# A written order of a unit's tensor instructions, replaced by one worked out from costs

## The chip, the cores and the metric

The kernel runs on one core of one Trainium2 chip. The metric is the device time of one execution in microseconds (us).

## The reference

The program is a small hybrid network on x of shape 4 x 1024 x 256 in fp32: attention A with 16 heads of width 16 and a causal mask, a mixture of experts, attention B, and the mixture again. Only attention A is touched by the change:

```python
q = (x @ Wq.T).reshape(Bx, Tx, H, dk)          # H = 16, dk = 16
k = (x @ Wk.T).reshape(Bx, Tx, H, dk)
v = (x @ Wv.T).reshape(Bx, Tx, H, dk)
scores = jnp.einsum('bthd,bshd->bhts', q, k) / math.sqrt(dk)
scores = jnp.where(causal_mask, -inf, scores)
attn = jax.nn.softmax(scores, axis=-1)
out = jnp.einsum('bhts,bshd->bthd', attn, v)
```

## The kernel before

Attention A (`attend_a`) works on 16 units. A unit u is four heads of one of the four sequences. Its 1024 positions are cut into eight blocks of 128. Scores are made twice, both times from bf16 parts of queries and keys.

**By query (q items, `scores_by_query`, L577 and L580).** The scores of a block of queries against its keys go to one of three PSUM buffers (`p_sn`, `RING = 3`), with the mask of a diagonal block added by one more matmul. VectorE (DVE) takes the row maximum (L541, `maxima`). There are NI = 40 such items per unit, numbered k = 0 to 39: 28 are 512 columns wide (some hold two heads side by side), eight are 384 wide (k = 3, 4, 16, 17, 22, 23, 36, 37) and four are 256 wide (k = 0, 2, 20, 34). Item k waits until the maximum of item k - 3 has been taken (`sn_read`). Items run ahead of their unit: during unit u the items 10 to 39 of unit u + 1 are issued, then the items 0 to 9 of unit u + 2.

**By key (s steps, `scores_by_key`, L594).** The scores of a block of keys against its queries go to one of three other PSUM buffers (`p_st`). Three extra rows of the contraction subtract the maxima. ScalarE (ACT) takes the exponential into `Pt` (L514). There are NS = 39 steps per unit, i = 0 to 38. The steps of key blocks kb = 0, 1, ... 7 end ahead of i = 8, 16, 22, 27, 31, 35, 37 and 39. The steps 8 to 11 and 31 to 34 are 384 columns wide, 37 and 38 are 256 wide, and the rest are 512. Step i waits for the exponential of step i - 3 (`exp_done`). GpSimd then zeroes the diagonal block of each kb (L491).

**Values (`values_of_pair`, L609).** The weights of two key blocks kb and kb + 1 are multiplied with V in fp32. The pairs are called 0, 2, 4 and 6 here; pair 6 is done inside the next unit. They cover 15, 11, 7 and 3 blocks of 128 queries.

TensorE (PE) runs all three kinds in one program order, so an instruction that waits holds up everything behind it. That order is a string, `UNIT_ORDER` (L339), with `s`, `q` and the number of a pair of values, read once per unit by `step` (L628). SP's queue issues the loads of a unit: the three rows of maxima (`max_rows`, L441) once `mT` is there, a part of the experts' weights (`load_w1`), then the queries and keys of unit u + 2 (L105, L107) once all s steps of unit u - 1 are done (`st_done`), then V.

The maxima of a unit go through five small DVE instructions (L547 to L556), a transpose on PE (`maxima_by_row`, L586) issued just ahead of item k = 2 of the next unit's items, a copy to `mT` and three small DMAs. Step 0 of a unit waits for them (`m_in`). In the last unit but one, in which item k = 2 is not issued any more, `step` calls `maxima_by_row` itself.

ACT also copies the finished outputs out of PSUM (L501) and stores them (L505): half 1 of the unit before after step 14, half 0 after step 34.

Of the kernel before, what the change touches and what calls it, by code (L numbers as in the profile page):

```python
# [13 lines left out]
P = 128  # L14
# [7 lines left out]
HG = 4  # L22
U = B * H // HG
QB = S // P
# [45 lines left out]
def rotating(body):  # L70

    for u in range(U):
        body(u, u % 3)
# [37 lines left out]
def project_qkv(nc, mem, g, x_dram, qk_dram):  # L111
# [29 lines left out]
    with nc.Block(no_gpsimd_drain=True) as block:  # L141
# [155 lines left out]
        def _(pe):  # L297
# [12 lines left out]
            def step(c, s, first, last):  # L310
# [25 lines left out]
RING = 3  # L336


UNIT_ORDER = ("sqsqssqsq6qsqsqsqsqssqsqsqssqqsqsqsq0qsq"  # L339
              "sqsqsqsqssqssqqsqsqsqsq2qqsqsqssqqssqq4q"  # L340
              "ssq")


def st_steps():


    steps = []
    for kb in range(QB):
        for c in range(kb // 4, 2):
            a, b = max(kb * P, 512 * c), 512 * (c + 1)  # L350
            n = {4: 1, 3: 1, 2: 2, 1: 4}[(b - a) // P] if kb < 7 else 2
            steps += [(kb, h, n, a, b) for h in range(0, HG, n)]
    return steps
# [28 lines left out]
def attend_a(nc, mem, g, qk_dram, o_dram):  # L382
# [4 lines left out]
    NI = len(items)  # L387
    AHEAD = 10
    steps = st_steps()
    NS = len(steps)  # L390
    assert NI % RING == 1 and NS % RING == 0
    assert UNIT_ORDER.count("s") == NS and UNIT_ORDER.count("q") == NI
    ends = [max(i for i, st in enumerate(steps) if st[0] == kb) + 1 for kb in range(QB)]

    Kst, Qst, kq_in = g["Kst"], g["Qst"], g["kq_in"]
# [11 lines left out]
    def turned_maxima(s):  # L407
        return p_sn[0:MROWS * HG * QB, (s + MT_ITEM) % RING, :].bitcast(BF16)[:, 4 * P:5 * P]
# [8 lines left out]
    def is_first(u):  # L417
        return isinstance(u, int) and u == 0

    def weights(kb, h, q0, q1):  # L420


        first = [S * (kb % 3) - P * sum(range(kb % 3)) for kb in range(4)] + [S, S + 4 * P, 2 * S - P, 2 * S + P]
        at = first[kb] - P * kb
        return Pt[:, h, at + q0:at + q1]
# [5 lines left out]
    with nc.Block(no_gpsimd_drain=True) as block:  # L431
# [129 lines left out]
        @block.tensor  # L561
        def _(pe):
            def scores_by_query(u, s, k):

                segments, hs, w, place = items[k]
                if k == 0:
                    pe.wait_ge(kq_in, LOADS * (u + 1))
                if k >= RING or not is_first(u):
                    pe.wait_ge(sn_read, NI * u + k + 1 - RING)
                if k == MT_ITEM + RING and not is_first(u):  # L570
                    pe.wait_ge(mT_done, u)
                if k == MT_ITEM and not is_first(u):
                    maxima_by_row(u - 1, s)
                for h, qb, k0, kw, col in segments:
                    out = p_sn[:, (s + k) % RING, col:col + kw]
                    diagonal = k0 + kw == (qb + 1) * P
                    mm = pe.matmul(out, Qst[0:ROWS, s, h, qb * P:(qb + 1) * P], Kst[0:ROWS, s, h, k0:k0 + kw],  # L577
                                   start=True, stop=True, skip_group_check=True)
                    if diagonal:
                        mm = pe.matmul(p_sn[:, (s + k) % RING, col + kw - P:col + kw], g["identb"][:, :], g["maskb"][:, :],  # L580
                                       start=False, stop=True, skip_group_check=True)
                mm.then_inc(sn_done, 1)

            def maxima_by_row(u, s):
                pe.wait_ge(mp_done, u + 1)
                pe.transpose(turned_maxima(s), mpart[:, :, :, :].rearrange("p r h q -> p (r h q)"),  # L586
                             g["identb"][:, :]).then_inc(mr_done, 1)

            def scores_by_key(u, s, i):
                kb, h0, n, a, b = steps[i]  # L590
                if not (is_first(u) and i < RING):
                    pe.wait_ge(exp_done, NS * u + i + 1 - RING)
                for j in range(n):
                    mm = pe.matmul(p_st[:, i % RING, j * (b - a):(j + 1) * (b - a)],  # L594
                                   Kst[0:ROWS + MROWS, s, h0 + j, kb * P:(kb + 1) * P],
                                   Qst[0:ROWS + MROWS, s, h0 + j, a:b], start=True, stop=True, skip_group_check=True)
                mm.then_inc(st_done, 1)

            def values(u, s, kb, c):
                if c == kb // 4:  # L600
                    pe.wait_ge(mask_done, QB * u + kb + 1)
                if kb == 0 and c == 0:
                    pe.wait_ge(v_in, 16 * (u + 1))
                    if not is_first(u):
                        pe.wait_ge(o_copied[0], u)
                        pe.wait_ge(o_copied[1], u)
                a = max(kb * P - 512 * c, 0)
                for h in range(HG):
                    mm = pe.matmul(p_o[PAD * h:PAD * (h + 1), c, a:512], Vst[:, s, kb, PAD * h:PAD * (h + 1)],  # L609
                                   weights(kb, h, 512 * c + a, 512 * (c + 1)),  # L610
                                   start=(kb == 0), stop=(kb == 4 * c + 3))
                if c == 1:
                    mm.then_inc(pv_done, 1)

            def values_of_pair(u, s, kb):
                for k in (kb, kb + 1):
                    for c in range(kb // 4, 2):
                        values(u, s, k, c)

            for k in range(NI):
                scores_by_query(0, 0, k)
            for k in range(AHEAD):
                scores_by_query(1, 1, k)
            pe.wait_ge(ones_done, 1)

            def step(u, s):  # L628

                pe.wait_ge(m_in, 48 * (u + 1))  # L630
                i = done = 0
                left = U - 1 - u
                count = NI if left >= 2 else NI - AHEAD if left == 1 else 0
                for what in UNIT_ORDER:
                    if what == "s":
                        scores_by_key(u, s, i)
                        i += 1
                        if left == 1 and done == count and i == NS - 6:
                            maxima_by_row(u + 1, (s + 2) % 3)
                    elif what == "q":  # L640
                        k = AHEAD + done
                        if k < min(NI, AHEAD + count):
                            scores_by_query(u + 1, (s + 1) % 3, k)
                        elif done < count:
                            scores_by_query(u + 2, (s + 2) % 3, k - NI)
                        done = min(done + 1, count)
                    elif int(what) < QB - 2:
                        values_of_pair(u, s, int(what))
                    elif not is_first(u):
                        values_of_pair(u - 1, (s + 2) % 3, int(what))  # L650

            rotating(step)
            values_of_pair(U - 1, (U - 1) % 3, QB - 2)

# [1357 lines left out]
def program(nc, a, out):  # L2012
# [6 lines left out]
    with ExitStack() as whole:  # L2019
# [20 lines left out]
        with ExitStack() as heads:  # L2040
            early = Mem(nc, heads)
            g["Kst"] = early.sb("Kst", [P, 3, HG, S], BF16)
            g["Qst"] = early.sb("Qst", [P, 3, HG, S], BF16)
            phase(project_qkv, "a1_", a["x"], qk_dram)
            phase(attend_a, "a2_", qk_dram, o_dram)
# [58 lines left out]
```

## Time and profile before

| | us |
|---|---|
| three executions | 1840.7, 1830.27, 1836.56 (median 1836.56) |
| the profiled execution, its own time | 1840.7 |
| its span in the trace | 1839.0 |
| PE, DVE, ACT, POOL busy in it | 1686.0, 1292.1, 840.6, 785.7 |
| DVE reductions L541, x640 | 355.7 |
| ACT exponentials L514, x624 | 302.0 |

The span is what the engines' instructions cover, and the execution's own time is 1.7 us longer. Matmul records overlap, so PE's busy time is more than the time for which the array streams. L numbers are lines of the kernel. PEld is the weight load of PE, and an idle time ahead of it is where PE's program order stood still. In a timeline row the last bracket is the idle time of that engine just before, and what ended it; a row of several instructions joins a run of them without a gap.

### The profile page before, as it was taken

The numbers are of one execution on the slowest core, as the hardware profiler recorded it, in microseconds if no ns is written. First come the engines' busy times: TensorE is split into PE (matmuls) and PEld (weight loads), VectorE is DVE, ScalarE is ACT, GpSimd is POOL, SyncE is SP. The second block draws the span as 40 slices with busy tenths as digits, with TensorE's granted clock in tenths as the row PEclk, the third lists the DMA queues.
The fourth block names the chain that finished last, engine by engine and source line by source line (L and its number), as shares of the span: only waits on it lengthen the run. The fifth ranks groups of instructions, "written<-read, shape, count | busy, mean of one in ns | idle before, by whom it ended". The sixth has DMA issues, their size and how long they took to land. (4 is left out here: it accounts for less than half of the span.)

```text
span 1839.0 us, 29866 instructions
## 1 busy us (share of the span) xinstructions
PE 1686.0 (92%) x8300; PEld 964.3 (52%) x8301; DVE 1292.1 (70%) x2668; ACT 840.6 (46%) x1706; POOL 785.7 (43%) x771
## 2 busy tenths in 40 slices
PE   7989999999997885999999998799964999999998
PEld 3544444444442773666666665345442666666665
DVE  5559788888881766777777775368866777777765
ACT  3424776776776442333333332557553333333332
POOL 4341111111111232666666664225642566666664
PEclk9988999999999876999999999899965999999999
DMA  5753453453431854222222222301123222222222
GB/s 143 185 136 89 109 126 105 118 127 106 116 94 52 190 193 151 46 44 45 44 45 46 46 46 36 99 0 47 46 95 130 40 46 46 46 46 46 42 45 36
DMA packets 104682, 149.16 MB, mean 81 GB/s; under 512 B 18128, under 2 KB 86736, under 8 KB 101520
## 3 DMA queue, kind: packets, MB, share of 16 engines
q1 hardware_dynamic: 67718, 99.46, 20.2%
q0 software_dynamic: 31808, 37.32, 12.8%
q10 hardware_dynamic: 5066, 11.27, 1.8%
q8 instruction: 44, 0.72, 0.2%
q14 instruction: 46, 0.38, 0.1%
HBM read 82.54 MB, written 56.69 MB: 76 GB/s over the span
## 5 line engine op out<-in xcount | busy, mean ns | idle before, releaser
L541 DVE TENSOR_REDUCE a_mx<-a_p_sn 128x1 f32<-128x512 f32 (+3 forms) x640 | 355.7, 629 | 67.0 <-PE a_p_sn L577 52.6
L514 ACT ACTIVATE a_Pt<-a_p_st 128x512 f32<-128x512 f32 (+2 forms) x624 | 302.0, 592 | 154.0 <-PE a_p_st L594 153.8
L1295 ACT ACTIVATE e_y<-e_yb,wt 128x256 f32<-128x256 f32 x142 | 72.2, 508 | 506.5 <-DVE e_yb L1322 506.5
L1255 PE MATMUL e_p_y<-w,e_hT 128*128 x1136 | 270.2, 381 | 2.0 <-ACT e_hT L1289 2.0
L1234 PE MATMUL e_p_g<-values_then_w,e_tT 128*128 x568 | 269.9, 598 | 0.0
L1234 PE MATMUL e_p_l<-values_then_w,e_tT 128*128 x568 | 267.2, 593 | 0.0
L1255 PEld LDWEIGHTS e_p_y<-w,e_hT 128*128 128x128 f32 x1136 | 216.5, 191 | 92.1 <-issue 66.7
L577 PE MATMUL a_p_sn<-Kst,Qst 96*128 96x512 bf16 (+3 forms) x768 | 239.1, 340 | 10.6 <-PEq L141 7.4
L491 POOL TENSOR_SCALAR_AFFINE_SELECT a_Pt<-a_Pt 128x512 f32<-128x512 f32 x128 | 81.6, 637 | 374.7 <-ACT a_Pt L514 374.7
L594 PE MATMUL a_p_st<-Qst,Kst 99*128 99x512 bf16 (+3 forms) x768 | 211.8, 329 | 9.0 <-DMA Qst<-a_mT 4.7
L1143 POOL DMA_INDIRECT xs<-t_rows,token x142 | 140.8, 992 | 99.5 <-DVE token L1081 48.2
L1339 DVE TENSOR_TENSOR e_lin<-e_p_l,R 128x512 f32<-128x512 f32 x142 | 98.2, 692 | 115.1 <-PE e_p_l L1234 115.1
L1149 POOL DMA_INDIRECT wt<-pick_weights,pick x142 | 152.4, 1074 | 43.2 <-issue 43.2
L1335 DVE TENSOR_TENSOR e_glu<-e_p_g,R 128x512 f32<-128x512 f32 x142 | 98.2, 692 | 101.6 <-PE e_p_g L1234 89.3
L1206 POOL DMA_INDIRECT x_rows<-e_y,result x71 | 115.0, 1620 | 123.1 <-ACT e_y L1295 123.1
L1206 POOL DMA_INDIRECT out<-e_y,result x71 | 115.0, 1620 | 121.3 <-ACT e_y L1295 118.5
L609 PE MATMUL a_p_o<-a_Pt,a_Vst 128*32 128x512 f32 (+3 forms) x1536 | 138.3, 493 | 0.9 <-POOL a_Pt L491 0.8
L1234 PEld LDWEIGHTS e_p_g<-values_then_w,e_tT 128*128 128x128 f32 x568 | 98.1, 193 | 69.1 <-issue 69.0
L1234 PEld LDWEIGHTS e_p_l<-values_then_w,e_tT 128*128 128x128 f32 x568 | 97.1, 191 | 69.4 <-issue 69.4
L577 PEld LDWEIGHTS a_p_sn<-Kst,Qst 96*128 96x128 bf16 x768 | 75.7, 99 | 105.6 <-DVE a_mx L541 49.6
L1878 PE MATMUL b_p_s<-b_nT,b_gT 128*128 128x512 f32 x256 | 120.2, 618 | 2.8 <-ACT b_p_s L1550 2.8
L1244 PEld LDWEIGHTS e_p_h<-ident,e_hid 128*128 128x128 f32 x568 | 70.4, 140 | 79.3 <-issue 44.8
(207 smaller groups left out, 2498.4 us busy)
## 6 DMA issues: line engine op xcount, KB each, us to landing
qk_parts<-a_part SPq DMA_DIRECT2D x64, 192.0 KB, 2.9
a_Vst<-values_then_w SPq DMA_DIRECT2D x16, 512.0 KB, 18.4
o_rows<-a_OT ACTq DMA_DIRECT2D x32, 256.0 KB, 3.5
values_then_w<-in_mlp SPq DMA_DIRECT2D x16, 512.0 KB, 4.3
t_rows<-R SPq DMA_DIRECT2D x16, 512.0 KB, 3.0
R<-in_mlp_b SPq DMA_DIRECT2D x16, 512.0 KB, 7.7
Kst<-qk_parts SPq DMA_DIRECT2D x14, 384.0 KB
Qst<-qk_parts SPq DMA_DIRECT2D x14, 384.0 KB
```

The costliest lines, as they stand in the source:

```text
L514: act.activation(weights(kb, slice(h, h + n), a, b), p_st[:, i % RING, 0:n * (b - a)].rearrange("p (n w) -> p n w", n=n), ACT.Exp, scale=D ...
L541: dve.tensor_reduce(mx[:, hs[0]:hs[-1] + 1, place], p_sn[:, (s + k) % RING, 0:w * len(hs)].rearrange("p (h w) -> p h w", w=w), AX.X, ALU.m ...
L577: mm = pe.matmul(out, Qst[0:ROWS, s, h, qb * P:(qb + 1) * P], Kst[0:ROWS, s, h, k0:k0 + kw], start=True, stop=True, skip_group_check=True)
L594: mm = pe.matmul(p_st[:, i % RING, j * (b - a):(j + 1) * (b - a)], Kst[0:ROWS + MROWS, s, h0 + j, kb * P:(kb + 1) * P], Qst[0:ROWS + MROWS ...
L609: mm = pe.matmul(p_o[PAD * h:PAD * (h + 1), c, a:512], Vst[:, s, kb, PAD * h:PAD * (h + 1)], weights(kb, h, 512 * c + a, 512 * (c + 1)), s ...
L1143: pool.indirect_dma_start(out=g["xs"][:, j % 2, :], out_offset=None, in_=t_dram, in_offset=bass.IndirectOffsetOnAxis(ap=g["token"][:, j:j ...
L1149: pool.indirect_dma_start(out=g["wt"][:, j:j + 1], out_offset=None, in_=w_dram, in_offset=bass.IndirectOffsetOnAxis(ap=g["pick"][:, j:j + ...
L1206: pool.indirect_dma_start(out=acc, out_offset=bass.IndirectOffsetOnAxis(ap=g["result"][:, j:j + 1], axis=0), in_=y[:, j % 2, :], in_offset ...
L1234: mm = pe.matmul(bank[:, s, :], tT[:, s, k * P:(k + 1) * P], g["w1"][:, bass.ds(e, 1), k, cols].rearrange("p a n -> p (a n)"), start=(k == ...
L1255: mm = pe.matmul(p_y[:, s, 0:D], hT[:, s, k * P:(k + 1) * P], g["w2"][:, bass.ds(e, 1), k, :].rearrange("p a n -> p (a n)"), start=(k == 0 ...
L1335: dve.tensor_tensor(glu[:, s, :], p_g[:, s, :], bias(0), ALU.add).then_inc(g_read, 1)
L1878: mm = pe.matmul(p_s[:, j % 2, half, :], gT[:, k, q * P:(q + 1) * P], nT[:, b % 2, k, half * 512:(half + 1) * 512], start=(k == 0), stop=( ...
```

## The change

The string goes. In its place `attend_a` builds a list `work`: all 39 s steps in order, with a pair of values after the last step of key blocks 0, 2, 4 and 7. Each entry has a cost: SHARE = 4 per block of 128 columns of an s step, and 4 per block of 128 queries of a pair of values. After each entry of the list the q items are issued up to the share of the total cost that has been spent. The call of `maxima_by_row` in the last unit but one moves from "ahead of step NS - 6" to "as soon as that unit's count of q items is reached".

```diff
-UNIT_ORDER = ("sqsqssqsq6qsqsqsqsqssqsqsqssqqsqsqsq0qsq"
-              "sqsqsqsqssqssqqsqsqsqsq2qqsqsqssqqssqq4q"
-              "ssq")
...
+            SHARE = 4
+            after = {ends[0] - 1: 6, ends[2] - 1: 0, ends[4] - 1: 2, NS - 1: 4}
+            work = []
+            for i, (kb, h, n, a, b) in enumerate(steps):
+                work.append(("scores", i, SHARE * n * (b - a) // P))
+                if i in after:
+                    kb = after[i]
+                    cost = sum(HG * (4 - max(k - 4 * c, 0)) for k in (kb, kb + 1) for c in range(kb // 4, 2))
+                    work.append(("values", kb, cost))
+            total = sum(w[-1] for w in work)
...
-                i = done = 0
-                left = U - 1 - u
+                done = spent = 0
+                left = U - 1 - u if isinstance(u, int) else U
                 count = NI if left >= 2 else NI - AHEAD if left == 1 else 0
-                for what in UNIT_ORDER:
-                    if what == "s":
+                for kind, i, cost in work:
+                    if kind == "scores":
                         scores_by_key(u, s, i)
-                        i += 1
-                        if left == 1 and done == count and i == NS - 6:
-                            maxima_by_row(u + 1, (s + 2) % 3)
-                    elif what == "q":
+                    elif i < QB - 2:
+                        values_of_pair(u, s, i)
+                    elif not is_first(u):
+                        values_of_pair(u - 1, (s + 2) % 3, i)
+                    spent += cost
+                    while done < min(count, NI * spent // total):
                         k = AHEAD + done
-                        if k < min(NI, AHEAD + count):
+                        if k < NI:
                             scores_by_query(u + 1, (s + 1) % 3, k)
-                        elif done < count:
+                        else:
                             scores_by_query(u + 2, (s + 2) % 3, k - NI)
-                        done = min(done + 1, count)
-                    elif int(what) < QB - 2:
-                        values_of_pair(u, s, int(what))
-                    elif not is_first(u):
-                        values_of_pair(u - 1, (s + 2) % 3, int(what))
+                        done += 1
+                    if left == 1 and done == count:
+                        maxima_by_row(u + 1, (s + 2) % 3)
+                        left = 0
```

## Rows read from the trace of the kernel before

**Rows 1.** Windows of 27.5 us: busy time by engine, clock, DMA share, GB/s.
```profile
205.00:232.50 27.50, 25.74 (x204) 11.27 (x197) 20.52 (x40) 17.14 (x35) 4.46 (x7) 0.94 0.41 116
...
260.00:287.50 27.50, 27.40 (x231) 13.02 (x229) 23.44 (x47) 19.82 (x42) 5.10 (x8) 1.00 0.45 117
```

**Rows 2.** Waits in the attention phase, 150 to 595 us.
```profile
DVE a_mx L541 <- PE a_p_sn L577: 52.6, 39, 2.5
...
PEld a_p_st L594 <- ACT a_Pt L514: 40.2, 131, 0.8
...
PEld a_p_sn L577 <- DMA Qst<-qk_parts: 8.4, 9, 1.7
...
PEld a_p_st L594 <- DMA Qst<-a_mT: 5.6, 5, 2.0
```

**Rows 3.** Groups of instructions by shape, the same phase: busy, mean ns.
```profile
L514 ACT ACTIVATE a_Pt<-a_p_st 128x512 f32<-128x512 f32 x464 | 243.2, 631 | 87.4 <-PE a_p_st L594 87.2
...
L541 DVE TENSOR_REDUCE a_mx<-a_p_sn 128x1 f32<-128x512 f32 x360 | 224.1, 682 | 52.8 <-PE a_p_sn L577 52.6
...
L541 DVE TENSOR_REDUCE a_mx<-a_p_sn 128x1 f32<-128x384 f32 x118 | 59.7, 547 | 0.0
```

**Rows 4.** Timeline, 287 to 291 us: start us, us, engine, what, count [idle before].
```profile
287.15 1.72 ACT L514 ACTIVATE a_Pt<-a_p_st 128x384 f32<-128x384 f32 x4 [2.90 <-PE a_p_st L594]
...
288.16 1.84 SPq L441 DMA_DIRECT2D Qst<-a_mT  x3
...
288.75 0.59 ACT L501 COPY a_OT<-a_p_o 128x512 f32<-128x512 f32 x1
...
289.22 0.63 ACT L514 ACTIVATE a_Pt<-a_p_st 128x512 f32<-128x512 f32 x1
...
289.57 1.71 PE L609 MATMUL a_p_o<-a_Pt,a_Vst 128*32 128x512 f32 x16
```

**Rows 5.** Timeline, 291 to 304 us.
```profile
291.22 0.39 PE L577 MATMUL a_p_sn<-Kst,Qst 96*128 96x512 bf16 x1
...
291.65 10.65 DVE L541 TENSOR_REDUCE a_mx<-a_p_sn 128x1 f32<-128x512 f32 x19 [0.79 <-PE a_p_sn L577]
...
291.91 0.32 SPq L105 DMA_DIRECT2D Kst<-qk_parts  x1
...
293.99 0.86 PE L609 MATMUL a_p_o<-a_Pt,a_Vst 128*32 128x256 f32 x16
...
295.42 4.65 ACT L514 ACTIVATE a_Pt<-a_p_st 128x512 f32<-128x512 f32 x10 [0.56 <-PE a_p_st L594]
...
299.92 0.63 ACT L501 COPY a_OT<-a_p_o 128x512 f32<-128x512 f32 x1
...
300.95 3.43 PE L609 MATMUL a_p_o<-a_Pt,a_Vst 128*32 128x512 f32 x32
```

**Rows 6.** Timeline, 304 to 315 us.
```profile
304.30 0.10 PEld L577 LDWEIGHTS a_p_sn<-Kst,Qst 96*128 96x128 bf16 x1 [0.84 <-issue]
...
304.54 0.38 PE L594 MATMUL a_p_st<-Qst,Kst 99*128 99x512 bf16 x1
...
304.74 7.33 DVE L541 TENSOR_REDUCE a_mx<-a_p_sn 128x1 f32<-128x512 f32 x13 [2.44 <-PE a_p_sn L577]
...
304.75 0.38 PE L577 MATMUL a_p_sn<-Kst,Qst 96*128 96x512 bf16 x1
...
304.95 6.48 ACT L514 ACTIVATE a_Pt<-a_p_st 128x512 f32<-128x512 f32 x13 [2.86 <-PE a_p_st L594]
...
310.88 2.57 PE L609 MATMUL a_p_o<-a_Pt,a_Vst 128*32 128x256 f32 x32
...
312.97 0.19 DVE L556 TENSOR_TENSOR a_mpart<-a_mrest,a_mpart 128x32 bf16<-128x32 f32 x1
...
313.38 0.10 PEld L577 LDWEIGHTS a_p_sn<-Kst,Qst 96*128 96x128 bf16 x1 [0.84 <-DMA Qst<-qk_parts]
...
314.33 1.72 ACT L514 ACTIVATE a_Pt<-a_p_st 128x384 f32<-128x384 f32 x4 [2.90 <-PE a_p_st L594]
```

More of the change, by code:

```diff
@@ L391, in attend_a @@
     assert NI % RING == 1 and NS % RING == 0
-    assert UNIT_ORDER.count("s") == NS and UNIT_ORDER.count("q") == NI
     ends = [max(i for i, st in enumerate(steps) if st[0] == kb) + 1 for kb in range(QB)]
```

## The prediction

> **What bounds the kernel now.** I first read the busy time by stretches of time, to find the phase that the change touches and how even it is. `attend_a` runs from 124 us to 593 us of the 1839 us span. In an undisturbed window of 27.5 us PE is marked busy for 27.4 us, DVE for 23.4, ACT for 19.8, and the clock is 1.00 [rows 1]. PE looks full but is not, since matmul records overlap. The waits of the phase show it: PE's weight loads stand still for ACT 131 times and for DMA 14 times, while DVE waits 52.6 us for PE in 39 pieces [rows 2]. None of the three is the bound all the time. So the timeline of one unit is the view that decides.
>
> A unit repeats every 27.18 us (287.15 to 314.33) [rows 4, 6]. Its anchors are the four blocks of values, during which PE makes no scores, and DVE and ACT live on what their three PSUM buffers hold:
>
> - values 4 start at 289.57, the next q item at 291.22: 1.65 us, DVE idle 0.79 [rows 4, 5]
> - from 291.22 to values 0 at 300.95: 9.73 us, with values 6 at 293.99 inside. DVE runs without a gap from 291.65 (19 reductions, 10.65 us), ACT from 295.42 (10 exponentials, 4.65 us) up to the copy at 299.92 [rows 5]
> - values 0 until 304.30: 3.35 us, DVE idle 2.44, ACT 2.86 [rows 5, 6]
> - 304.30 to values 2 at 310.88: 6.58 us, DVE and ACT both 13 without a gap [rows 6]
> - values 2 until 313.38: 2.50 us, ACT then idle 2.90 [rows 6]
> - 313.38 to the next values 4 (289.57 + 27.18 = 316.75): 3.37 us.
>
> The rates: durations of neighbours overlap. The 19 reductions are 14 of 682 ns, four of 547 and one narrower, and took 10.65 us, so I take 0.60 us from start to start for 512 columns, 0.46 for 384 and 0.34 for 256 [rows 3, 5]. ACT: 13 exponentials in 6.48 us with the last at its full 0.63, so 0.488 us each. The run of 10 (six wide, four of 384) then gives 0.39 for a 384 one [rows 3, 5, 6]. The ACT copy moves the next exponential by 0.47 (288.75 to 289.22) [rows 4]. PE needs 0.21 per matmul of 512 columns (304.54 to 304.75) [rows 6]. From a q item's issue to its reduction 0.43 (291.22 to 291.65) [rows 5].
>
> **The change, part by part.** No instruction is added or removed. Working the cost loop through gives this order of a full unit (the number of a pair of values stands for it):
>
> old: sqsqssqsq6 qsqsqsqsqssqsqsqssqqsqsqsq0 qsqsqsqsqsqssqssqqsqsqsqsq2 qqsqsqssqqssqq4 qssq
> new: ssqsqsqsqsqsqsq6 sqsqssqsqsqsqsqssqsqsqsq0 qqqsqsqsqsqsqsqssqsq2 qqqssqsqssqsqsqs4 qq
>
> Counting q/s between the anchors, old: 4 to 6 has 6/7, 6 to 0 has 13/13, 0 to 2 has 13/13, 2 to 4 has 8/6. New: 9/8, 12/14, 11/9, 8/8.
>
> (a) Values 4 to values 0. DVE has 21 items in place of 19, ACT 22 steps in place of 20. Values 6 start when item 16 is out. It waits for the maximum of item 13, the sixth of a run that starts 0.43 after the restart: 0.43 + 5 x 0.60 = 3.43, and 0.68 to its end plus about 0.13 until PE moves, 4.24. Then 0.25 for item 16 itself puts values 6 at 4.5 us (old: 293.99 - 291.22 = 2.8). Their start to the first exponential behind them was 1.43 us, with one q item between [rows 5]; now step 8 comes first, 1.2: ACT restarts at 5.7. From there 14 steps run. Old: 10 exponentials, and the copy at 299.92, when PE is one step and a block of values from resting, so that the copy's 0.47 fell under values 0. New: the copy still stands behind step 14, and seven steps stand behind it. Step 21, the last before values 0, waits for exponential 18: 5.7 + 4 x 0.39 + 6 x 0.488 + 0.47 = 10.65 for the start of number 18, + 0.63 + 0.13 = 11.4. Then step 21 (0.21) and item 28 (0.21), and values 0 at 11.9 us instead of 9.73: +2.2. DVE alone would allow 10.7 (two wide reductions later than before, 0.60 each), so here ACT ends last. The bound below is DVE's, +1.2; above I take +2.6 (0.2 us of lost coupling at each of the two `ss`).
>
> (b) Values 0 to values 2. DVE has 11 items in place of 13: item 39 waits for the maximum of item 36, which starts at 0.43 + 6 x 0.60 + 0.34 = 4.37 and is done at 5.05 with the reaction; with its own 0.27 and PE a little behind, values 2 start at 5.5 us instead of 6.58: -1.1. ACT starts two items later (`qqq`), which costs 0.4 us only if ACT were last here; with nine steps x 0.488 = 4.4 us it is not.
>
> (c) Values 2 to values 4. Steps 37 and 38 now stand ahead of values 4. Step 38 waits for exponential 35, and the copy of half 0 stands between 34 and 35. Old: exponential 35 starts at 289.22, that is 3.02 us after PE's restart at 313.38 - 27.18 = 286.20, and ends at 3.65 [rows 4, 6]. The three q items in a row push step 31 back by 0.22. So exponential 35 ends at 3.87, step 38 goes at 4.0, values 4 at 4.2 instead of 3.37: +0.8. All that time the eighth q item has been out, and DVE has nothing behind it until values 4 are over. The bounds: nothing, if values 4 cover it, and +1.0.
>
> (d) The last unit but one. `maxima_by_row` now comes ahead of values 2, as soon as item 39 is out. DVE still has its last reductions and the chain of five: old, values 2 start at 310.88, the chain ends at 312.97 + 0.19 [rows 6]. PE stands still in place of running values 2: +2.3, plus 0.3 for the extra backlog: +2.6, once. The bounds: 0 and 3.
>
> (e) The DMA waits. PE waits 5.6 us in five pieces for `max_rows` and up to 1.7 us for the loads of queries and keys [rows 2]. Step 0 will come (4.2 - 3.37) less 0.25 = 0.6 us later after the copy of the maxima (SP starts their DMAs at 288.16 [rows 4]), so five waits lose up to 0.6 each: about -2.5. Step 38 ahead of values 4 also lets SP pass `st_done` earlier: the loads that started at 291.91 can start once the maxima and the weights are issued, about 290.7. That removes the part of the 1.7 us wait that exceeds 0.84: -0.9.
>
> (f) The other waits of the moved work: values 0 wait for the masks of key blocks 0 and 1, and now stand behind six steps more; values 4 stand behind all exponentials of their blocks. Nothing. The last unit has no q items and is paced by ACT; values 4 ahead of values 6 at its end are the same work. Nothing.
>
> Sum: (a) + (b) = +1.1 in 15 units (those that have both), 16.5 us; (c) +0.8 in 14 units, 11.2; (d) 2.6; (e) -3.4. Together +27 us. On the profiled execution's own 1840.7 us that is 1867.7; the median of the three runs is 4.1 us lower, so I predict 1836.56 + 27.4 = 1864 us, +1.5%. About 0.5%, 9 us, is what a measurement of this kernel can tell from no change.
>
> The window from 205 to 232.5 us shows the clock at 0.94, and there a wait of PE for the maxima's DMA (2.0 us, the longest) falls [rows 1, 2]: about 3.3 us of it at 1.2 GHz, which is 1.7 us of lost array time. The Trainium skill, "TensorE: Matmul & The Clock Gate", section "A second HAM failure mode: psum-queue depth-cycling", tells of a kernel whose TensorE idled for moments between groups of matmuls and whose clock went back and forth between its two levels for it. By that rule the added waits of (a) and (c) would lower the clock in many units. This trace speaks against it so far: the short waits of every unit leave the clock at 1.00, and my sum takes no such loss.
>
> **The rivals.**
>
> R1, stretch (a) stays with DVE. If ACT catches up between values 6 and 0, (a) and (b) cancel (+1.2 - 1.1), and (c), (d), (e) remain: 1.4 + 11.2 + 2.6 - 3.4 = +12, 1849 us. For it: DVE has no gap in this stretch now [rows 5]. Against it: ACT has none behind 295.42 either.
>
> R2, the DMA loads are what holds a unit (the other side: faster). In nine units PE's first q item behind values 2 is put down to the loads, mostly 0.84 us [rows 2, 6]. If that is a real wait, loads issued 1.2 us earlier end it: 9 x 0.84 = 7.6 us, and the five waits for maxima 5.6, in all -13 us, 1823 us, provided that (a) and (c) cost nothing. It decides if the queries and keys land later than PE's own end of values 2. Against it: behind values 0, where no load is awaited, the same 0.84 us stands [rows 6], so it is how values end.
>
> R3, no change. PE's queue and the three buffers absorb (a) and (c), as only the order moves and no work: within 9 us of 1836. It needs DVE's idle 0.79 us behind values 4 [rows 5] to stay. For it: each engine has slack over the unit (23.4 of 27.5 us for DVE [rows 1]).
>
> R4, the clock falls as well. If in each of 14 units 3.3 us ran at 1.2 GHz, 1.7 us x 14 = 23 us come on top of the sum: 1888 us.
>
> **How the numbers follow.** The forecast (27 us, with its own range of +17 to +40, 1853 to 1876) 0.62; R1 0.17; R2 0.05; R3 0.10; R4 0.06. The time is the forecast's, 1864. The range takes in the forecast's bounds and R1: 1842 to 1877, which leaves out R2, most of R3 and R4. Slower by over 9 us: forecast, R4, nearly all of R1 and a little of R3, 0.85; within 9 us 0.10; faster 0.05.
>
> **What would show it.** The distance between two transposes L586 should go from 27.18 to about 29.1 us. From the q item behind values 4 to values 0: 11.9 us (DVE-bound: 10.9), with DVE idle in it. From values 0's end to values 2: 5.5. From values 2's end to values 4: 4.2, and DVE idle ahead of the first reduction behind values 4 about 1.6 us in place of 0.79. In the unit at 550 us a PE wait of over 2 us for DVE ahead of L586. If the waits for the loads of queries and keys vanish and the 0.84 us stays as a wait for nothing, R2 is dead. The prediction is wrong if PE gets past step 38 without waiting, or if ACT's exponentials between values 6 and 0 are not back to back.

## The result, and the profile after

| | before | changed |
|---|---|---|
| median us | 1835.45 (4 runs) | 1864.62 (4 runs, 1863.25 to 1872.85) |
| the profiled execution, own time and span | 1840.7, 1839.0 | 1861.96, 1860.2 |
| distance of two transposes, most units | 27.18 | 29.10 |

The changed kernel is slower by the ratio 1.0164, with a 95% interval of 1.0129 to 1.0199. The medians lie 29.2 us apart. The two profiled executions lie only 21.3 us apart, and the points on (e) and on the median below say why. The kernel before, measured again beside the experiments, stood at 1838.2 (e1 to e4), 1836.85 (e5 to e8) and 1835.84 us (e9, e10). So medians from different experiments can be compared to about 3 us only, and the length of a unit in the traces, which in most units repeats to 0.01 us, carries the argument.

Two stretches of the changed kernel's timeline, nearly one and a half units. Columns: start, duration, engine, line, what, count, and in brackets the idle time just before. L508 is the exponential, L535 the reduction, L603 the values, L495 the copy.

```profile
291.71 0.21 DVE L530 COPY a_mT<-a_p_sn 96x128 bf16<-96x128 bf16 x1
...
292.72 0.62 ACT L495 COPY a_OT<-a_p_o 128x512 f32<-128x512 f32 x1
...
293.18 0.66 ACT L508 ACTIVATE a_Pt<-a_p_st 128x512 f32<-128x512 f32 x1
...
293.89 0.11 PEld L588 LDWEIGHTS a_p_st<-Qst,Kst 99*128 99x128 bf16 x2 [0.58 <-ACT a_Pt L508]
...
294.11 1.71 PE L603 MATMUL a_p_o<-a_Pt,a_Vst 128*32 128x512 f32 x16
...
296.18 9.85 DVE L535 TENSOR_REDUCE a_mx<-a_p_sn 128x1 f32<-128x512 f32 x17 [1.44 <-PE a_p_sn L571]
...
300.24 0.86 PE L603 MATMUL a_p_o<-a_Pt,a_Vst 128*32 128x256 f32 x16
...
301.40 3.17 ACT L508 ACTIVATE a_Pt<-a_p_st 128x384 f32<-128x384 f32 x7 [0.72 <-PE a_p_st L588]
...
304.42 0.63 ACT L495 COPY a_OT<-a_p_o 128x512 f32<-128x512 f32 x1
```

```profile
305.51 3.05 ACT L508 ACTIVATE a_Pt<-a_p_st 128x512 f32<-128x512 f32 x6
...
306.31 2.48 DVE L535 TENSOR_REDUCE a_mx<-a_p_sn 128x1 f32<-128x512 f32 x4 [0.29 <-PE a_p_sn L574]
...
307.14 0.10 PEld L588 LDWEIGHTS a_p_st<-Qst,Kst 99*128 99x128 bf16 x1 [0.38 <-ACT a_Pt L508]
...
307.68 3.43 PE L603 MATMUL a_p_o<-a_Pt,a_Vst 128*32 128x512 f32 x32
...
311.04 0.33 PEld L571 LDWEIGHTS a_p_sn<-Kst,Qst 96*128 96x128 bf16 x3 [0.84 <-issue]
...
311.47 6.13 DVE L535 TENSOR_REDUCE a_mx<-a_p_sn 128x1 f32<-128x512 f32 x11 [2.67 <-PE a_p_sn L571]
...
312.12 5.21 ACT L508 ACTIVATE a_Pt<-a_p_st 128x512 f32<-128x512 f32 x9 [3.56 <-PE a_p_st L588]
...
316.57 2.58 PE L603 MATMUL a_p_o<-a_Pt,a_Vst 128*32 128x256 f32 x32
...
319.08 0.10 PEld L571 LDWEIGHTS a_p_sn<-Kst,Qst 96*128 96x128 bf16 x1 [0.84 <-issue]
...
320.80 0.21 DVE L530 COPY a_mT<-a_p_sn 96x128 bf16<-96x128 bf16 x1
...
323.20 1.71 PE L603 MATMUL a_p_o<-a_Pt,a_Vst 128*32 128x512 f32 x16
```

These rows answer to [rows 4 to 6]:

- Values 2 to values 4: values 2 end at 319.08 - 29.10 = 289.98, values 4 start at 294.11. That is 4.1 us, against 3.37 before. Behind the copy at 292.72 comes exponential 35 at 293.18. Step 38 waits 0.58 us for its end at 293.84 (293.89), and values 4 stand behind step 38.
- Behind values 4 DVE has been idle for 1.44 us (296.18), before 0.79.
- Values 6 start at 300.24, 4.49 us after values 4 end (294.11 + 1.64). ACT restarts at 301.40, and the copy comes at 304.42, 3.26 us ahead of values 0. It was 1.03 us ahead of them before [rows 5]. ACT has no idle time from 301.40 to the end of the stretch, as the row at 305.51, too, has no bracket. The last step before values 0 waits 0.38 us for ACT (307.14), while DVE has a gap of 0.29 us (306.31).
- Values 0 start at 307.68, 11.93 us after values 4 end, before 9.73. DVE idles 2.67 us over them and ACT 3.56, before 2.44 and 2.86 [rows 6].
- Values 0's end (311.04) to values 2 (316.57): 5.53 us, before 6.58.
- The two copies of the maxima at 291.71 and 320.80 are 29.09 us apart, one unit.

The waits of the whole phase, here 150 to 625 us, to be read against [rows 2]; each row is who waits, for whom, us in total, times, the longest:

```profile
DVE a_mx L535 <- PE a_p_sn L571: 61.6, 34, 2.7
...
PEld a_p_st L588 <- ACT a_Pt L508: 59.9, 164, 0.9
...
PEld a_p_st L588 <- DMA Qst<-a_mT: 1.5, 3, 0.6
```

DVE waits longer for PE (61.6 us, before 52.6), PE waits for ACT longer (59.9 us in place of 40.2), and the waits for DMA are nearly gone: 1.5 us for the maxima in place of 5.6. No row for the loads of queries and keys is left, while the 0.84 us behind a block of values stands on as "issue" (311.04, 319.08). One new wait is there: 2.7 us for DVE ahead of the transpose L580 in the last unit but one. The next rows show it, with the values 2 that follow it:

```profile
580.92 0.12 PEld L580 LDWEIGHTS a_p_sn<-identb,a_mpart 128*96 128x96 bf16 x1 [2.75 <-DVE a_mpart L550]
...
581.11 4.23 PE L603 MATMUL a_p_o<-a_Pt,a_Vst 128*32 128x256 f32 x32
...
585.27 0.28 PEld L588 LDWEIGHTS a_p_st<-Qst,Kst 99*128 99x128 bf16 x3 [1.66 <-issue]
```

Those values 2 take 4.16 us until the next step (585.27) in place of 2.51. The windows say why. Behind the window's bounds and length stand the busy times of PE, PEld, DVE, ACT and POOL, then the granted clock:

```profile
581.10:585.20 4.10, 4.10 (x33) 1.28 (x32) 0.22 (x1) 0.00 (x0) 0.00 (x0) 0.59 0.21 41
...
588.50:591.60 3.10, 3.10 (x19) 0.61 (x18) 0.00 (x0) 0.87 (x3) 1.22 (x2) 0.53 0.24 90
...
260.00:289.10 29.10, 28.38 (x233) 12.40 (x229) 23.85 (x47) 19.91 (x41) 5.03 (x8) 1.00 0.42 111
```

The third window is an ordinary unit, with the clock at 1.00. The second holds values 4 of the same last unit but one, also near half clock; e4 below has that without the wait, so only the slow values 2 are put down to it. In the traces of e3, e5 and e6, which keep the wait, values 2 there took 2.57, 4.25 and 4.27 us as recorded (here 4.23); in e1 and e4, which don't have it, 2.57. So the slow block came in three of four executions with the wait and in none of two without.

### The profile page after: what moved, and what is told of

Read it like the earlier page. It is cut to its first block and busy times, and to the rows that moved or that the text cites. A ratio compares the mean times of both kernels' runs of the same rounds, so it can differ in the third digit from the quotient of the medians.

```text
span 1860.2 us, 29866 instructions
## 1 busy us (share of the span) xinstructions
PE 1705.2 (92%) x8300; PEld 957.7 (51%) x8301; DVE 1299.8 (70%) x2668; ACT 845.8 (45%) x1706; POOL 781.4 (42%) x771
## 5 line engine op out<-in xcount | busy, mean ns | idle before, releaser
L535 DVE TENSOR_REDUCE a_mx<-a_p_sn 128x1 f32<-128x512 f32 (+3 forms) x640 | 360.9, 629 | 79.2 <-PE a_p_sn L571 61.6
L508 ACT ACTIVATE a_Pt<-a_p_st 128x512 f32<-128x512 f32 (+2 forms) x624 | 307.8, 580 | 177.6 <-PE a_p_st L588 173.6
L588 PE MATMUL a_p_st<-Qst,Kst 99*128 99x512 bf16 (+3 forms) x768 | 217.5, 330 | 13.7 <-ACT a_Pt L508 11.2
L603 PE MATMUL a_p_o<-a_Pt,a_Vst 128*32 128x512 f32 (+3 forms) x1536 | 141.7, 503 | 0.0
L588 PEld LDWEIGHTS a_p_st<-Qst,Kst 99*128 99x128 bf16 x768 | 66.3, 98 | 98.7 <-ACT a_Pt L508 59.9
```

Source lines behind the costliest of these rows:

```text
L508: act.activation(weights(kb, slice(h, h + n), a, b), p_st[:, i % RING, 0:n * (b - a)].rearrange("p (n w) -> p n w", n=n), ACT.Exp, scale=D ...
L535: dve.tensor_reduce(mx[:, hs[0]:hs[-1] + 1, place], p_sn[:, (s + k) % RING, 0:w * len(hs)].rearrange("p (h w) -> p h w", w=w), AX.X, ALU.m ...
```

## The experiments

"Stretch" is the time between two blocks of values, read as above, and "unit" is the distance between two transposes in most units.

**e1, the end of the unit put back.** The string is the old mechanism, filled with the new order up to values 2.

```diff
+UNIT_ORDER = ("ssqsqsqsqsqsqsq6sqsqssqsqsqsqsqssqsqsqsqsq0"
+              "qqqsqsqsqsqsqsqssqsq2qqsqsqssqqssqq4qssq")
```

> The order is the changed kernel's up to values 2 and the old one from there to the end of the unit, with the transpose of the last unit but one at its old place. If the losses stand where the prediction put them and don't touch each other, the unit takes 28.35 us: 29.10 less the 0.75 us between values 2 and values 4 (4.12 back to 3.37), with 11.9 us from the restart behind values 4 to values 0 and 5.54 from values 0 to values 2 left as in the changed kernel. Then 14 x 0.75 + 2.7 = 13 us less than the changed kernel, about 1851 us. Rival: only the sum of the order counts, since each stretch hands its backlog to the next; then putting back the end of the unit takes back more or less than 0.75 us, and the stretch behind values 4 changes its length too.

Measured: 1853.76 us, ratio 1.0084 (1.0057 to 1.0111); unit 28.35 us to the hundredth. Values 2, 4 and 6 of one unit:

```profile
287.73 2.57 PE L609 MATMUL a_p_o<-a_Pt,a_Vst 128*32 128x256 f32 x32
...
293.62 1.71 PE L609 MATMUL a_p_o<-a_Pt,a_Vst 128*32 128x512 f32 x16
...
299.75 0.86 PE L609 MATMUL a_p_o<-a_Pt,a_Vst 128*32 128x256 f32 x16
```

From 287.73 + 2.51 to 293.62 are 3.38 us, and from there to values 6 6.13 us, which is values 4 (1.64) and the 4.49 of the changed kernel. Stretch (a) kept its whole length (4.49, 0.79 and 6.65) although it now begins with the old tail `qssq`. Nothing is handed over. The waits for the maxima's DMA are back at 4.3 us. The time is 10.9 us under the changed kernel's, against 13 expected.

**e2, the mirror.**

```diff
+UNIT_ORDER = ("sqsqssqsq6qsqsqsqsqssqsqsqssqqsqsqsq0"
+              "qsqsqsqsqsqssqssqqsqsqsqsq2qqqssqsqssqsqsqs4qq")
```

> The mirror of the first: the old order up to values 2, then the changed one (steps 37 and 38 ahead of values 4). If the losses are independent, the unit takes 27.18 + 0.75 = 27.93 us, values 2 to values 4 4.1 us, all else as of old; 14 x 0.75 = 10.5 us more than the kernel before, less what the later step 0 saves of the waits for DMA (up to 5 us): about 1842 us. Rival: the longer stretch only lets DVE and ACT start fuller into the next one, so that the unit stays within 0.2 us of 27.18 and the time within 3 us of the kernel before.

Measured: 1843.37 us, against 1838.2 for the kernel before, ratio 1.0021 (0.9991 to 1.0051). That is +5 us, inside what the runs can tell apart; the unit tells it, 27.93 us, exactly 0.75 more.

```profile
262.87 1.71 PE L609 MATMUL a_p_o<-a_Pt,a_Vst 128*32 128x512 f32 x16
...
264.94 10.65 DVE L541 TENSOR_REDUCE a_mx<-a_p_sn 128x1 f32<-128x512 f32 x19 [1.44 <-PE a_p_sn L577]
...
278.03 7.33 DVE L541 TENSOR_REDUCE a_mx<-a_p_sn 128x1 f32<-128x512 f32 x13 [2.44 <-PE a_p_sn L577]
```

DVE idles 1.44 us ahead of 264.94 as in the changed kernel, runs its 19 reductions in the old 10.65 us, and idles the old 2.44 us over values 0. The waits for the maxima fell from 5.6 to 1.0 us, which is about what is missing between 14 x 0.75 = 10.5 us and the measured 5. That it is the cause was not tested further.

**e3, the copy of half 1 moved ahead.**

```diff
-                    if i == ends[1] - 2 and not first:
+                    if i == ends[0] - 1 and not first:
                         copy_out(u - 1, 1)
```

> The changed kernel with ScalarE's copy of output half 1 behind step 7, ahead of the exponentials that stand behind values 6, where ScalarE idles anyway, in place of behind step 14. If ScalarE ends last between values 6 and values 0, that stretch shrinks from 6.65 to about 6.2 us, the unit from 29.10 to 28.6, and the time by 15 x 0.47 = 7 us to 1857.5. If VectorE ends last there, the stretch stays at 6.65 and the time within 2 us of 1864.6.

Measured: 1857.51 us, ratio 1.0103 (1.0036 to 1.0169); unit 28.74 us.

```profile
300.28 0.86 PE L603 MATMUL a_p_o<-a_Pt,a_Vst 128*32 128x256 f32 x16
...
301.21 0.58 ACT L495 COPY a_OT<-a_p_o 128x512 f32<-128x512 f32 x1 [0.37 <-PE a_p_o L603]
...
301.69 3.12 ACT L508 ACTIVATE a_Pt<-a_p_st 128x384 f32<-128x384 f32 x7
```

And at the end of the same stretch:

```profile
306.82 0.10 PEld L588 LDWEIGHTS a_p_st<-Qst,Kst 99*128 99x128 bf16 x1 [0.38 <-ACT a_Pt L508]
...
307.36 3.43 PE L603 MATMUL a_p_o<-a_Pt,a_Vst 128*32 128x512 f32 x32
```

The copy (301.21) now lies mostly where ACT waited anyway. Values 0 come 7.08 us after values 6 start instead of 7.44: 0.36 of the 0.47 us. ACT still ends last: the last step before values 0 waits 0.38 us for it (306.82), as in the changed kernel. The rest is lost at the start of the stretch: the copy has to wait for values 6, and the first exponential comes 1.41 us after their start (301.69) in place of 1.16.

**e4, the transpose of the last unit but one put back.**

```diff
-                    if left == 1 and done == count:
+                    if left == 1 and (kind, i) == ("scores", NS - 7):
```

> The changed kernel with the transpose of the maxima in the last unit but one back behind step 32, as of old. The wait of 2.7 us ahead of it goes and nothing comes in its place: 2.7 us less, once, 1862 us; the units before are unchanged at 29.10 us. Rival: the maxima then reach step 0 of the last unit later, and the wait comes back there, so that the time stays.

Measured: 1860.22 us, ratio 1.0103 (1.0041 to 1.0165), 4.4 us under the changed kernel's median; the units are unchanged at 29.10. Values 2 take their 2.57 us, and the transpose behind them waits for nothing:

```profile
580.39 2.57 PE L603 MATMUL a_p_o<-a_Pt,a_Vst 128*32 128x256 f32 x32
...
583.24 0.22 PE L580 MATMUL a_p_sn<-identb,a_mpart 128*96 128x128 bf16 x1
```

The waits for the maxima at step 0 stay small in the whole phase, 1.7 us after 1.5, so the wait did not come back there. The times are too uncertain to tell 2.7 from 4.4 us, as the kernel before alone stood 2.75 us higher beside e4; what is shown is the wait that is gone from the trace.

**e5, the copy of half 0 moved back.**

```diff
-                    if i == ends[5] - 1:
+                    if i == NS - 3:
                         copy_out(u, 0)
-                    if i == ends[5]:
+                    if i == NS - 2:
                         store(u, 0)
```

> The changed kernel with ScalarE's copy of output half 0 behind step 36 in place of behind step 34, so that exponential 35, for which step 38 waits ahead of values 4, starts 0.47 us earlier. If that wait is what lengthens the stretch from values 2 to values 4, it shrinks from 4.12 to 3.65 us, the unit from 29.10 to 28.63, and the time by 14 x 0.47 = 6.6 us. Rival: the three q items in a row and the two more steps fill the stretch by themselves; then it stays within 0.1 us of 4.12.

Measured: 1859.03 us, ratio 1.0128 (1.0095 to 1.0162); unit 28.68 us. The exponentials 31 to 36 now run in one piece, and the copy starts with values 4:

```profile
292.51 2.62 ACT L508 ACTIVATE a_Pt<-a_p_st 128x384 f32<-128x384 f32 x6 [2.99 <-PE a_p_st L588]
...
294.96 0.65 ACT L495 COPY a_OT<-a_p_o 128x512 f32<-128x512 f32 x1
...
294.98 1.71 PE L603 MATMUL a_p_o<-a_Pt,a_Vst 128*32 128x512 f32 x16
```

Values 2 to values 4 take 3.70 us, 0.42 less. The waits for the maxima came back:

```profile
PEld a_p_st L588 <- DMA Qst<-a_mT: 5.6, 5, 1.5
```

**e6, half of the reductions' work.** The reductions of the items 17 to 28 read half of their columns, so those maxima leave out half of the scores.

```diff
-                                      p_sn[:, (s + k) % RING, 0:w * len(hs)].rearrange("p (h w) -> p h w", w=w),
+                                      p_sn[:, (s + k) % RING, 0:w * len(hs)].rearrange("p (h w) -> p h w", w=w)
+                                      [:, :, 0:w // 2 if 17 <= k <= 28 else w],
```

> The changed kernel, with the row maxima of the items 17 to 28 (those between values 6 and values 0) taken over half of their columns, which leaves half of the scores out of these maxima. VectorE then has 12 reductions of about 0.33 us there in place of 0.60. If ScalarE ends last between values 6 and values 0, the stretch stays at 6.65 us and only VectorE's idle time behind it grows. If VectorE or the coupling of both sets it, it shrinks by 0.5 us or more.

Measured: 1861.99 us, one run, unit 29.10 us.

```profile
296.52 6.31 DVE L535 TENSOR_REDUCE a_mx<-a_p_sn 128x1 f32<-128x512 f32 x11 [1.44 <-PE a_p_sn L572]
...
300.59 0.86 PE L604 MATMUL a_p_o<-a_Pt,a_Vst 128*32 128x256 f32 x16
...
305.68 0.42 DVE L535 TENSOR_REDUCE a_mx<-a_p_sn 128x1 f32<-128x256 f32 x1 [0.41 <-PE a_p_sn L575]
```

And around values 0:

```profile
308.02 3.43 PE L604 MATMUL a_p_o<-a_Pt,a_Vst 128*32 128x512 f32 x32
...
311.81 4.48 DVE L535 TENSOR_REDUCE a_mx<-a_p_sn 128x1 f32<-128x512 f32 x8 [3.25 <-PE a_p_sn L572]
```

DVE now has gaps (0.41 at 305.68) and idles 3.25 us over values 0, and values 0 still come 7.43 us after values 6. VectorE does not set this stretch. Together with e3 and with PE's waits for ACT ahead of values 0 this names ACT.

**e7, less work for PE in the old order.** The three lines that add the mask to the scores by query (L579 to L581) are left out.

> The kernel before without the matmul that adds the causal mask to the scores by query; the maxima then take in the masked keys of the diagonal block, which shifts the exponentials and their sums alike. It takes 32 matmuls of 128 columns (1.8 us of TensorE) out of each unit. If TensorE's own work were the bound of the old order, the unit would shrink from 27.18 to about 25.4 and the time by 27 us. If VectorE and its three buffers set the stretches, only values 2 to values 4 shrinks, by 0.2 us, and the time by 3 us.

Measured: 1826.1 us against 1836.85, ratio 0.9944 (0.9925 to 0.9964); unit 26.78 us. That is 0.40 us less, twice the 0.2 and far from the 1.8. Values 2 to values 4 gave 0.23 us of it, as forecast; the other 0.17 us came from the other stretches, which were forecast to stay. So PE's own work is not the bound of the old order. That the maxima and their three buffers are is read from DVE's runs without a gap [rows 5, 6] and not shown by e7.

**e8, values 0 cut in two.** On top of e7, the copy of half 1 stands behind step 4, and `1` in the string stands for key block 1 alone.

```diff
+UNIT_ORDER = ("sqsqssqsq6qsqsqsqsqssqsqsqssqqsqsqsq0qsq"
+              "sqsqsqs1qssqssqqsqsqsqsq2qqsqsqssqqssqq4"
+              "qssq")
...
+                    elif what in "01":
+                        for c in range(2):
+                            values(u, s, int(what), c)
```

> The kernel before, without the mask's matmul as in the third of these, with the copy of output half 1 behind step 4, and with values 0 cut in two: key block 0 at the old place, key block 1 five pairs of q and s later. If VectorE's idle 2.44 us behind a long block of values is what the old order still loses, it falls to about 0.8 + 0.7 us, the unit to about 26.1 us, and the time by 14 to 17 us to about 1822. Rival: the loads of the next queries and keys, of which the old order had no slack left, then come too late and take the gain back as DMA waits.

Measured: 1822.75 us against 1836.85, ratio 0.9918 (0.9901 to 0.9934); unit 26.55 us. The same place in e7, then in e8:

```profile
295.11 3.43 PE L606 MATMUL a_p_o<-a_Pt,a_Vst 128*32 128x512 f32 x32
...
298.90 7.33 DVE L541 TENSOR_REDUCE a_mx<-a_p_sn 128x1 f32<-128x512 f32 x13 [2.37 <-PE a_p_sn L577]
...
299.12 6.48 ACT L514 ACTIVATE a_Pt<-a_p_st 128x512 f32<-128x512 f32 x13 [2.85 <-PE a_p_st L591]
```

```profile
296.11 1.92 PE L606 MATMUL a_p_o<-a_Pt,a_Vst 128*32 128x512 f32 x16
...
298.39 3.08 DVE L541 TENSOR_REDUCE a_mx<-a_p_sn 128x1 f32<-128x512 f32 x5 [0.87 <-PE a_p_sn L577]
...
298.61 2.56 ACT L514 ACTIVATE a_Pt<-a_p_st 128x512 f32<-128x512 f32 x5 [1.90 <-PE a_p_st L591]
...
302.35 4.56 DVE L541 TENSOR_REDUCE a_mx<-a_p_sn 128x1 f32<-128x512 f32 x8 [0.88 <-PE a_p_sn L577]
...
302.57 4.03 ACT L514 ACTIVATE a_Pt<-a_p_st 128x512 f32<-128x512 f32 x8 [1.40 <-PE a_p_st L591]
```

The one gap of 2.37 us has become two of 0.87 and 0.88, so DVE's idle time fell by 0.6 us, but the unit only by 0.23. The expected 26.1 us did not come. The rows of ACT suggest why: its idle time over the two halves rose from 2.85 to 1.90 + 1.40 = 3.30 us, and the last two steps before values 2 wait for it (0.35 and 0.24 us), where in e7 the last two items waited for DVE (0.38 and 0.35). How the loss divides was not tested. The rival, that the loads come too late, is not what the waits show: PE's waits for the loads of queries and keys are 8.8 us, in e7 9.5, and those for the maxima 5.2, in e7 4.1. The copy of half 1, moved in e8 as well, changed nothing in the old order: values 6 to values 0 take 6.89 us in e7 and in e8.

**e9, the loads of the weights behind those of queries and keys,** on top of e8: `load_w1(u - 1)` behind `load_v` in place of `load_w1(u)` at the end of SP's step.

> The kernel with values 0 cut in two, and SP issues the experts' weights of a unit one unit later, behind the loads of queries, keys and V, in place of ahead of them. If the loads of queries and keys are what PE waits for in some units (8.8 us in nine pieces, of which 0.84 each is how values end, so about 1 to 2 us in all), they land earlier by what the 512 KB took, and the time falls by up to 2 us. The waits for the maxima (5.2 us) don't depend on that queue order and stay. Rival: nothing waits for these loads; no change.

Measured: 1824.2 us, ratio 0.994 (0.9919 to 0.996), the same as e8 within both intervals. PE's wait put down to these loads stayed (10.2 us in 11 pieces, after 8.8 in nine, of which 0.84 us each is how values end). The rival fits: no gain is seen, though one of up to 2 us would be inside the intervals.

**e10, the new order with every repair:** e3, e4, e5 and e7's lines on the changed kernel.

> The changed kernel's order kept, with all repairs at once: copy of half 1 behind step 7, copy of half 0 behind step 36, the transpose of the last unit but one behind step 32, and no mask matmul in the scores by query. If the parts add up as they did alone, the unit takes 29.10 - 0.36 - 0.42 = 28.3 us, less up to 0.4 for the mask (as in the old order), so 27.9 to 28.3, and the time about 1849 us: still slower than the kernel before, since 22 steps and 21 items between values 4 and values 0 stay. Rival: the order itself is not the cost and the repairs bring it to the kernel before.

Measured: 1838.57 us, ratio 1.002 (1.0003 to 1.0037); unit 27.64 us, better than the 27.9 to 28.3 expected.

With the repairs the new order is 0.2% above the kernel before, as the rival had it. But the mask's lines are among them, and the old order gains by them too. The fair comparison is e7, which has the same work: against it the new order is still 0.86 us per unit longer, of 1.92 at first. The two copies account for 0.36 + 0.42 = 0.78 us of a unit. Leaving out the mask was then worth 29.10 - 0.78 - 27.64 = 0.68 us in the new order, against 0.40 in the old one: that is the term which the expectation had too small.

## Why the prediction was right, and where its terms were off

1864 us was forecast against a measured median of 1864.62, with a range of 1842 to 1877. A unit of 29.1 us was forecast and 29.10 measured. Three slips in its working matter little: the new order as printed lacks one `sq` between 6 and 0, while the counts behind it, 12/14, are right; the sum is 27 us in one place and 27.4 in the next; and DVE's own bound for values 0 is 10.7 us once and 10.9 twice. Step by step:

- **(a) values 4 to values 0, +2.2 us.** Predicted 4.5, 5.7 and 11.9 us for values 6, ACT's restart and values 0; measured 4.49, 5.65 and 11.93. That ACT ends last there was the step that could have failed, and R1 said so. The last step before values 0 waits for ACT (307.14), and the exponentials between values 6 and 0 stand back to back. e6 took work from DVE and nothing moved; e3 took 0.47 us from ACT and 0.36 came back. R1 is dead.
- **(b) values 0 to values 2, -1.1 us.** Predicted 5.5, measured 5.53. The later start of ACT behind `qqq` cost nothing.
- **(c) values 2 to values 4, +0.8 us.** Predicted 4.2, measured 4.12, and step 38 waits for ACT ahead of values 4 (293.89) as the prediction required. e2 shows it alone (+0.75), e1 takes it away alone (-0.75), and e5 shows that the copy in front of exponential 35 is 0.42 us of it. The bound "nothing, if values 4 cover it" is excluded by e2's longer unit and by DVE's 1.44 us behind them (1.6 forecast).
- **(d) the last unit but one, +2.6 us.** The wait is 2.7 us. What was missed is what came behind it in this execution: values 2 at a granted clock of 0.59, near the lower level of 1.2 GHz, 1.65 us more. It came in e5 and e6 as well, but in e3, with the same wait, they ran at full speed, so this is not a fixed price.
- **(e) the waits for DMA, -3.4 us.** This is the term that was mis-sized. In the profiled pair the 15 distances between transposes sum to 413.8 us before and 435.3 after. 15 units of 27.18 are 407.7 us, so 6.1 us of the first sum were not the order's: three units took 30.57, 28.64 and 28.81 us. The changed kernel's sum is 1.2 us below 15 x 29.10. So about 7 us of extras went in this pair, not 3.4. One part that the term left out is in the rows: with the waits for the maxima went the stretch at half clock that the unit of 30.57 us held, 3.4 us at 0.51, which is 1.7 us of array time. The rest was not taken apart. Own time against own time the forecast was 1867.7, and 1861.96 came.
- **The median.** The measured terms are (a) and (b) 15 x 1.15, (c) 14 x 0.75 and (d) 2.7 us, together 30.5. The medians moved by 29.2, so only about 1 us of (e) shows between them. The profiled pair moved by 21.3: there some 7 us of extras went, and the first matmul of the phase came 2.1 us earlier in the changed kernel's execution (121.32 against 123.44 us), ahead of anything that the change touches. That the forecast met the median to a microsecond is partly luck. The change was forecast 1.8 us too small, and the median of before, 1836.56 in the forecast, came down by 1.1 us with its fourth execution. And (e) was taken from the slowest execution of before; that the others have fewer of these waits fits the medians, but no trace of them is at hand.
- **(f), nothing for masks and the last unit.** No mask wait of more than 1.1 us in all is left.

**R2** (the loads hold a unit) is dead by its own sign: the loads' waits are gone from the list and the 0.84 us stands as "issue". e9 moved the weights out of their way for nothing. **R3** (slack absorbs it) is dead by the units. **R4** (the clock falls as well): every window of 27.5 us of the changed kernel between 177.5 and 562.5 us stands at 1.00 although PE waits 59.9 us for ACT in 164 short pieces over the phase. By the rule of the Trainium skill, "TensorE: Matmul & The Clock Gate", section "A second HAM failure mode: psum-queue depth-cycling", such micro-idling can make the clock go back and forth. The windows of this trace do not show it for waits under 1 us; the half-speed stretches of this phase lie behind waits of 2.0 us (before: the wait ends at 208.8, and the clock is 0.51 from 209.3 to 212.7 us) and 2.7 us (after), at the start of the phase and in its last units.

The Trainium skill, "Perfetto Trace Analysis", says of consistent bubbles (section "Identifying Performance Opportunities") that the same gap coming back on the engine that should be saturated can mean too few buffers. DVE's gap over values 0 is such a gap, 2.37 to 3.25 us in the versions shown here that keep the block whole. More buffers were not tried, so whether they would close it is open. Cutting the block in two made it 1.75 us (e8).

## What to carry to other kernels

When one engine issues in program order for two others, read the timeline from block to block and ask of each stretch which engine's last result its closing instruction waits for; a balance over the whole unit by costs (here every s step and q item paid by columns) says nothing about that. A small side job of the pacing engine (here a copy of 0.47 us) costs nearly its full time if work is queued behind it (0.36 and 0.42 us came back) and little or nothing if it falls where the engine waits anyway. Stretches that end in a block longer than the buffers' backlog don't hand time over, so losses in different stretches add up and can be measured one at a time, as e1 and e2 show to 0.01 us. A saving that touches every stretch, such as the mask's, has to be measured in the order in which it is to be used: it was worth 0.40 us in one and 0.68 in the other.

## What the runs showed of the hardware that was not expected

- In the kernel before, PE's 2.0 us wait for the maxima's DMA was followed by 3.4 us at a granted clock of 0.51. In the changed kernel PE's wait of 2.75 us ahead of the transpose was followed by 4.1 us at a mean granted clock of 0.59, in which a block of values took 4.16 us in place of 2.51. With the same wait the block was as slow in e5 and e6, and in e3 it took 2.51. One wait of this length can cost 1.65 us more or nothing.
- Where the time from values 2 to values 4 is short, 3.4 to 3.7 us, PE waits for the maxima's DMA (before 5.6 us, e5 5.6, e1 4.3), and where it is 4.1 us it hardly does (e2 1.0, changed kernel 1.5). These are sums of one execution each. By them a part of a change ahead of such a wait is taken back: 14 x 0.75 us more showed as 5 us in e2.
- Leaving the mask out of the scores by query, which only moves the maxima, is a gain of 0.56% for the kernel before. With values 0 cut in two it is 0.8%: e8, at 1822.75 us, has the lowest median here. The intervals of e7 and e8 overlap; the unit, 26.55 after 26.78 us, tells them apart.
